# First-layer products of two of four batches from split operands instead of whole fp32, and the tail's buffers laid on earlier ones

## What was changed

Batches 0 and 1 keep whole fp32 in the first layer. For batches 2 and 3 the three products of the first layer are made from split operands in three passes. That needs high and low parts of the adjacency, of both weight halves (once each), and of the activations `h1`, `h1t` and `aht` (once per batch). The separate fp32 buffers `pt_w`, `w2h_w`, `ot_w`, `ff_w`, `h1t` and `aht` go, and their names are laid on whole buffers whose contents are dead by then. Bank numbers, the order of the heads, and the lists of all four engines are set anew.

```diff
+        ad_s = split("ad", [P, NT, N])
+        wij_s = split("wij", [P, 2, DT, D])
-        h1t = sb("h1t", [P, DT, N])
+        h1t_s = split("h1t", [P, DT, N])
+        h1_s = split("h1", [P, NT, D])
-        aht = sb("aht", [P, DT, N])
+        aht_s = split("aht", [P, DT, N])
-        pt_w, w2h_w = sb("pt_w", [P, NT, N]), sb("w2h_w", [P, NT, D])
-        ot_w, ff_w = sb("ot_w", [P, DT, N]), sb("ff_w", [P, DT, N])
+        h1t_w, aht_w, ot_w, ff_w, pt_w, w2h_w = y, yg, h_f, hs, wij[:, 0], wij[:, 1]
-        HEAD_ORDER = [[3, 1, 0, 2], [0, 2, 3, 1], [2, 3, 1, 0], [3, 2, 1, 0]]
+        HEAD_ORDER = [[3, 1, 2, 0], [3, 1, 2, 0], [1, 2, 3, 0], [3, 0, 1, 2]]
+        WHOLE_FIRST = 2
...
             # TensorE; own_products and neighbour_products are changed in the same way
             def gathered(b):
-                pe.wait_ge(ad_full, 1)
-                pe.wait_ge(h_full, NT * (b + 1))
+                whole = b < WHOLE_FIRST
+                if whole:
+                    pe.wait_ge(ad_full, 1)
+                    pe.wait_ge(h_full, NT * (b + 1))
+                else:
+                    pe.wait_ge(ad_lo_mask, AD_LO)
+                    pe.wait_ge(h1_hi, b + 1 - WHOLE_FIRST)
                 outs = [(tiles(BANK_AH[b])[:, f, :], f == 0,
-                         [(h_f[:, j, f * P:(f + 1) * P], adj_f[:, j, :]) for j in range(NT)]) for f in range(DT)]
-                whole_products(outs).then_inc(ah_psum, 1)
+                         [(h_f[:, j, f * P:(f + 1) * P], adj_f[:, j, :]) if whole else
+                          (parts(h1_s, slice(None), j, slice(f * P, (f + 1) * P)),
+                           parts(ad_s, slice(None), j, slice(None))) for j in range(NT)]) for f in range(DT)]
+                (whole_products(outs) if whole else products(outs, "lhs", h1_lo, b + 1 - WHOLE_FIRST)).then_inc(ah_psum, 1)
...
             # GpSimd, new
+            def wij_low(f):
+                low(wij_s[1][:, f], wij[:, f], wij_s[0][:, f], wij_hi, f + 1, wij_lo)
+            def h1_low(b):
+                pool.wait_ge(ah_psum, b)
+                pool.wait_ge(h_full, NT * (b + 1))
+                low(h1_s[1][:, :, :], h_f[:, :, :], h1_s[0][:, :, :], h1_hi, b + 1 - WHOLE_FIRST, h1_lo)
...
             # ScalarE, new (wij_high(f) likewise; h1t_high and aht_high take the place of keep_h1t and keep_aht)
+            def adjacency_high():
+                act.wait_ge(adj_in, 16)
+                nc.scalar.activation(ad_s[0][:, :, :], adj_i, ACT.Copy).then_inc(ad_hi, 1)
+            def h1_high(b):
+                act.wait_ge(ah_psum, b)
+                act.wait_ge(h_full, NT * (b + 1))
+                nc.scalar.activation(h1_s[0][:, :, :], h_f[:, :, :], ACT.Relu).then_inc(h1_hi, 1)
...
             # VectorE, new (adjacency_low and aht_low likewise)
+            def h1t_low(b):
+                dve.wait_ge(x1_psum, b)
+                keep_low(h1t_s[1][:, :, :], tiles(BANK_H1T[b]), h1t_s[0][:, :, :], h1t_hi, b + 1, h1t_lo)
...
             # GpSimd's list, early part
-            x_plus_bias(0)
+            x_plus_bias(1)
             rstd_1(2)
+            wij_low(0)
+            rstd_2(0)
             wv_low(0)
-            rstd_2(0)
+            h1_low(2)
+            wv_low(1)
+            wij_low(1)
             rstd_1(3)
...
             # TensorE's list, end (cut)
-            turn_out(2)
-            layer2(2, 3)
-            layer2(1, 3)
-            layer2(0, 3)
+            layer2(0, 3)
+            layer2(1, 3)
+            layer2(2, 3)
+            turn_out(2)
             rows_of(2, 3)
             ffn_hidden(2)
             turn_p(4, 3)
             turn_p(4, 4)
...
             # VectorE's list, end (cut)
             ffn_residual(1)
             statistics_3(1)
-            times_gamma(1)
-            output(1)
-            out_low(2)
             keep_f12_2(3)
             masked(2, 3)
             masked(2, 4)
             maxima_last(3)
+            out_low(2)
             maxima_last(4)
+            times_gamma(1)
             hidden(2)
+            output(1)
             inverse(4, 3)
+            hidden_low(2)
             inverse(4, 4)
```

More of the change, by code:

```diff
@@ L491, in own_products @@
             def own_products(b):
-                pe.wait_ge(wij_in[0], 16)
-                pe.wait_ge(h1t_kept, b + 1)
-                outs = [(tiles(BANK_X1[b])[:, i, :], i == 0,
-                         [(h1t[:, f, i * P:(i + 1) * P], wij[:, 0, f, :]) for f in range(DT)]) for i in range(NT)]
-                whole_products(outs, ends=False)
-            def neighbour_products(b):
-                pe.wait_ge(wij_in[1], 16)
-                pe.wait_ge(aht_kept, b + 1)
+                whole = b < WHOLE_FIRST
+                if whole:
+                    pe.wait_ge(wij_in[0], 16)
+                else:
+                    pe.wait_ge(wij_lo, 1)
+                pe.wait_ge(h1t_hi, b + 1)
+                outs = [(tiles(BANK_X1[b])[:, i, :], i == 0,
+                         [(h1t_w[:, f, i * P:(i + 1) * P], wij[:, 0, f, :]) if whole else
+                          (parts(h1t_s, slice(None), f, slice(i * P, (i + 1) * P)),
+                           parts(wij_s, slice(None), 0, f, slice(None))) for f in range(DT)]) for i in range(NT)]
+                if whole:
+                    whole_products(outs, ends=False)
+                else:
+                    products(outs, "lhs", h1t_lo, b + 1 - WHOLE_FIRST, ends=False)
+            def neighbour_products(b):
+                whole = b < WHOLE_FIRST
+                if whole:
+                    pe.wait_ge(wij_in[1], 16)
+                else:
+                    pe.wait_ge(wij_lo, 2)
+                pe.wait_ge(aht_hi, b + 1)
                 outs = [(tiles(BANK_X1[b])[:, i, :], False,
-                         [(aht[:, f, i * P:(i + 1) * P], wij[:, 1, f, :]) for f in range(DT)]) for i in range(NT)]
-                whole_products(outs).then_inc(x1_psum, 1)
+                         [(aht_w[:, f, i * P:(i + 1) * P], wij[:, 1, f, :]) if whole else
+                          (parts(aht_s, slice(None), f, slice(i * P, (i + 1) * P)),
+                           parts(wij_s, slice(None), 1, f, slice(None))) for f in range(DT)]) for i in range(NT)]
+                (whole_products(outs) if whole else products(outs, "lhs", aht_lo, b + 1 - WHOLE_FIRST)).then_inc(x1_psum, 1)
             def turn_h2(b):
@@ L630, in _ @@
             pe.wait_ge(columns1_ready, 3)
-            turn_h1(2)
-            pe.wait_ge(x1_ready, 1)
-            pe.wait_ge(deg_b_ready, 2)
             features(2, 0)
+            features(1, 0)
+            pe.wait_ge(h1t_lo, 1)
             features(0, 0)
[L636 to L640, removed]
+            own_products(2)
+            pe.wait_ge(aht_lo, 1)
             rows_of(0, 0)
@@ L642, in _ @@
             pe.wait_ge(wh_lo[2], 1)
+            turn_h2(1)
             rows_of(1, 0)
+            neighbour_products(2)
+            pe.wait_ge(z_ready[0], 1)
             gathered(3)
-            pe.wait_ge(z_ready[0], 1)
-            own_products(2)
-            neighbour_products(2)
             pe.wait_ge(z_ready[1], 1)
             turn_h1(3)
+            pe.wait_ge(wh_lo[1], 1)
+            features(0, 1)
+            own_products(3)
+            rows_of(0, 1)
+            neighbour_products(3)
@@ L650, in _ @@
+            pe.wait_ge(x1_ready, 3)
+            rows_of(1, 1)
+            turn_p(1, 0)
             pe.wait_ge(wh_lo[0], 1)
-            features(0, 1)
+            features(1, 1)
+            pe.wait_ge(z_ready[0], 2)
             turn_p(2, 0)
[L653 to L659, removed]
-            head_out(2, 0)
-            head_out(1, 0)
@@ L662, in _ @@
[L662 to L666, removed]
+            pe.wait_ge(x1_ready, 4)
+            head_out(1, 0)
+            pe.wait_ge(z_ready[1], 2)
+            turn_p(0, 0)
+            turn_p(3, 0)
+            pe.wait_ge(pt_lo[2], 1)
+            head_out(2, 0)
+            pe.wait_ge(hh_ready[1], 1)
             head_out(3, 0)
-            pe.wait_ge(hh_ready[1], 1)
-            turn_p(0, 0)
@@ L670, in _ @@
-            neighbour_products(3)
+            pe.wait_ge(pt_lo[0], 1)
+            features(2, 1)
+            pe.wait_ge(hh_ready[2], 1)
+            turn_h2(2)
             pe.wait_ge(wh_lo[1], 2)
-            features(2, 1)
+            head_out(0, 0)
             pe.wait_ge(hh_ready[3], 1)
[L674 to L678, removed]
             features(0, 2)
-            pe.wait_ge(hh_ready[0], 1)
@@ L681, in _ @@
-            turn_p(2, 1)
             pe.wait_ge(wh_lo[2], 2)
             layer2(3, 0)
+            layer2(1, 0)
+            rows_of(0, 2)
+            pe.wait_ge(hh_ready[0], 1)
+            turn_p(1, 1)
+            layer2(2, 0)
             pe.wait_ge(wh_lo[0], 2)
-            rows_of(0, 2)
-            layer2(1, 0)
+            rows_of(1, 2)
+            layer2(0, 0)
             turn_p(0, 1)
-            pe.wait_ge(pt_lo[1], 2)
+            pe.wait_ge(z_ready[0], 3)
```

(329 more changed lines are left out.)

400 lines of the change are left out of this document (179 added, 221 removed).

## The program it belongs to

```python
# x: (32, 256, 256) fp32; adj: (256, 256) int32, about one entry in 16 is 1
h = relu(layernorm(x))
deg = adj.sum(1)
x = x + deg * (h @ Wi.T + b) + adj @ (h @ Wj.T)          # first layer
h = relu(layernorm(x))
# second layer: four attention heads and an output head, on the same adjacency
Wh = h @ W_heads; e = leaky(f1[:, None] + f2[None, :]); attn = softmax(where(adj > 0, e, -1e9))
h = elu(attn @ Wh)                                        # per head, then concatenated
out = elu(the same attention with W_out on h)
y = relu(out @ w1 + b1) @ w2 + b2 + out
x = x + layernorm(y) * gamma + beta
```

## The kernel as it stood

| | |
|---|---|
| time, median of 3 runs | 148.83 us (148.79 to 148.84) |
| the profiled execution: its own time / span of its slowest core | 148.66 us / 146.9 us |
| spans of the eight cores | 145.4 to 146.9 us |
| mean granted TensorE clock of the cores | 0.985 to 0.997 |
| busy in the span: PE / DVE / ACT / POOL | 94% / 83% / 74% / 34% |
| chain that ended last, by engine | PE 86%, DVE 6%, issue 3%, ACT 2%, POOL 1% |

### One profiled run, no edit

How to read it: one execution, slowest core, us unless ns; L and a number is a source line. 1 busy time by engine, 2 the same in 40 slices (tenths; PEclk the granted TensorE clock), 3 DMA queues, 4 the chain that set the end, 5 groups by cost and what they waited for, 6 DMA issues and landing times.

```text
span 146.9 us, 3188 instructions; the slowest of 8 cores (145.4 to 146.9 us)
## 1 busy us (share of the span) xinstructions
PE 137.8 (94%) x972; PEld 127.2 (87%) x972; DVE 121.3 (83%) x405; ACT 108.4 (74%) x259; POOL 50.4 (34%) x52
## 2 busy tenths in 40 slices
PE   6999999999999999999999999999999999979920
PEld 2387888998999999999999999999999999958710
DVE  2247699999989997998498999979988999974982
ACT  4236968799989999788999549989969984073500
POOL 2104786232087036430793030330202430503630
PEclk9999999999999999999999999999999999999995
DMA  5789994000000000000000000000020000020022
GB/s 100 210 236 317 250 196 94 0 2 0 0 4 2 0 0 4 2 0 0 0 4 2 0 4 0 0 2 7 0 74 0 4 0 0 0 71 4 0 71 74
DMA packets 6707, 6.38 MB, mean 43 GB/s; under 512 B 801, under 2 KB 6562, under 8 KB 6690
## 3 DMA queue, kind: packets, MB, share of 16 engines
q1 hardware_dynamic: 6690, 6.17, 15.6%
HBM read 5.12 MB, written 1.05 MB: 42 GB/s over the span
## 4 chain that ended last, share of the span: by engine, by line
PE 86%; DVE 6%; issue 3%; ACT 2%; POOL 1%; POOLq 1%; DVEq 0%; ACTq 0%
PE bank L431 36%; PE bank L440 18%; PE bank L571 12%; PE bank L449 10%; PE bank L456 5%; PE bank L530 3%; PE bank L474 1%; DVE x_all L1478 1%; POOL ob L365 1%; DVE y_yg L1454 1%; POOL rs L285 1%; POOLq L34 1%; ACT ff_h L979 1%; ACT p_all L941 0%; DVE ff_lo L1179 0%
## 5 line engine op out<-in xcount | busy, mean ns | idle before, releaser
L907 ACT ACTIVATE p_all<-z_all,negm 128x256 f32<-128x256 f32 x40 | 19.9, 506 | 0.0
L358 POOL TENSOR_TENSOR p_all<-p_all,rinv 128x512 f32<-128x512 f32 x7 | 7.9, 1126 | 30.7 <-DVE rinv L1349 30.7
L896 ACT ACTIVATE z_all<-z_all,f 128x256 f32<-128x256 f32 x40 | 17.5, 504 | 1.1 <-DVE m L1323 1.1
L1323 DVE CUSTOM_DVE_ANT_0 z_all<-bank,mask 128x256 f32<-128x256 f32 x40 | 14.6, 419 | 3.0 <-PE bank L530 2.8
L923 ACT ACTIVATE pt_hi<-bank 128x512 fp32r<-128x512 f32 x17 | 10.1, 596 | 5.4 <-PE bank L449 5.4
L431 PE MATMUL bank<-pt_hi,wh_hi 128*128 128x256 f32 x64 | 13.9, 298 | 0.0
L571 PE MATMUL bank<-wo_hi,ht_hi 128*128 128x258 f32 x64 | 13.6, 294 | 0.0
L449 PE MATMUL bank<-ident,p_all 128*128 128x128 f32 x80 | 12.2, 273 | 0.9 <-ACT p_all L907 0.8
L571 PE MATMUL bank<-wo_lo,ht_hi 128*128 128x258 f32 x64 | 12.9, 282 | 0.0
L431 PE MATMUL bank<-pt_hi,wh_lo 128*128 128x256 f32 x64 | 12.7, 279 | 0.0
L365 POOL TENSOR_TENSOR ob<-hh_all,b_r 128x512 f32<-128x512 f32 (+1 forms) x5 | 5.3, 1068 | 20.6 <-DVE hh_all L1386 12.3
(11 more groups left out here) (144 smaller groups left out, 398.4 us busy)
## 6 DMA issues: line engine op xcount, KB each, us to landing
z_all<-in_L_gnn_W_heads_dram SPq DMA_DIRECT2D x4, 256.0 KB, 7.8
hh_all<-in_L_gnn_W_out_dram SPq DMA_DIRECT2D x1, 1024.0 KB, 10.2
x_all<-in_x_dram SPq DMA_DIRECT2D x3, 256.0 KB, 6.4
out_dram<-x_all SPq DMA_DIRECT2D x3, 256.0 KB, 2.2
wij<-in_L_gnn_W_t_dram SPq DMA_DIRECT2D x2, 256.0 KB, 4.5
w_f<-in_L_gnn_w_dram SPq DMA_DIRECT2D x2, 256.0 KB, 7.5
x_all<-in_x_dram SPq DMA_DIRECT2D x2, 128.0 KB, 2.1
p_all<-in_adj_t_dram SPq DMA_DIRECT2D x1, 256.0 KB, 4.2
```

The source lines that it names most:

```text
L896: nc.scalar.activation(z[h][:, i, :], z[h][:, i, :], ACT.Prelu, bias=f1, alpha=SLOPE).then_inc(leaky_ready[h], 1)
L907: last = nc.scalar.activation(p[h][:, i, :], z[h][:, i, :], ACT.Exp, bias=m, accum_out=rsum[h][:, b, i, :])
L1323: last = nc.vector.tensor_tensor_reduce(z[h][:, i, :], tiles(BANK_ROWS[k][b])[:, h % 2, :], mask[:, i, :], 1.0, -3e38, ALU.add, ALU.max, m ...
```

## Forecast, written ahead of the run

TensorE was taken to bound the kernel where the change acts. Products -1.8, output turn -0.4, stalls +0.3 and tail +0.5 summed to -1.4 us, so 147.4 us, range 146.2 to 149.0.

## Timing with the edit

The kernel now needs 0.9% less time.

| | before | after |
|---|---|---|
| time, median | 148.84 us (148.79 to 149.63, 4 runs) | 147.28 us (146.94 to 147.94, 4 runs) |
| ratio after / before | | 0.991, 95% interval 0.9881 to 0.994 |
| profiled execution: its own time / span of its slowest core | 148.66 / 146.9 us | 146.98 / 145.2 us |
| busy PE / DVE / ACT / POOL | 137.8 / 121.3 / 108.4 / 50.4 us | 135.9 / 121.5 / 115.0 / 53.2 us |

The kernel became 0.9% faster: 1.3 us by the ratio, 1.56 us by the two medians. TensorE's busy time fell by 1.9 us, and ScalarE took on 6.6 us. VectorE's total hardly moved: the new low parts stand in place of work that went to the other two.

The account below looks back on a forecast made before the run.

Parts of the forecast that it names:

- The term of 1.8 us: First layer, dense part of TensorE: six products change from whole to split, 0.30 us less each, 1.8 us less in all.
- New waits of 0 to 0.5 us on TensorE, by the added parts: At features, 25 us: two new low parts precede GpSimd's second one of the head weights; just in time, stalls 0 to 0.5 us.
- VectorE would get about 3 us more: Added low parts on VectorE, about 0.6 us each: the adjacency once, two per batch, together about 3 us.
- The turn of the output behind layer2, up to 0.4 us: Moving the turn of the output behind layer2 was claimed to gain up to 0.4 us.
- VectorE's three steps moved behind that copy: Tail: behind the second-layer columns' copy, letting it follow TensorE forward; standing before the last softmax's inverses gives back 0.3 to 0.7 us.
- The sum: All terms together: -1.8 - 0.4 + 0.3 + 0.5 = -1.4 us, so 147.4 us.
- The other side, starved TensorE and 149.5 us: Low parts starve TensorE before 50 us (1.5 us), VectorE's moved steps lengthen the tail (1 us); slower by over 0.2%: 0.12.

## Looking back

### Why the prediction was right, and which terms missed

**The main cause.** Six products of the first layer moved from whole fp32 (8 instructions in the profile, 1.73 us) to three passes over split operands (12 instructions, 1.42 to 1.50 us), and TensorE had been busy practically without a gap from its first product to 128 us. Both halves of that were forecast and both hold. With the new lists kept and all batches whole, the kernel took 149.19 us, a ratio of 1.0006 (0.9974 to 1.0038) to the kernel before; with the split it took 147.28 us, a ratio of 0.991. With the parts made as in the changed kernel but these six products left whole, it took 149.81 us, a ratio of 1.0067 (1.0043 to 1.0091). Within the new lists the split is the whole gain, and the lists by themselves bring none that these intervals can tell; but the split needs them, as the last point shows.

**The term of 1.8 us** (six times 0.30 us; read from three whole products that were taken for those of one batch, and are of two, with the same size) was slightly too large. In the timeline of the changed kernel the products follow at 1.42 to 1.50 us, with a little lost at the change from a transpose to a product. At about 1.47 us, six of them save 6 x 0.26 = 1.6 us; the version with all batches whole was 1.65 us longer in the stretch that holds them, comparing the cores that waited least.

**New waits of 0 to 0.5 us on TensorE, by the added parts.** The size holds on half of the cores only: 0.32 us on four, 0.64 us on two, 0.7 us on one and 0.9 us on one. The profiled slowest core, with 0.64 us, lies outside the forecast. The place was wrong. GpSimd's second low part of the head weights, named as the tightest, ended at 23.8 us, and features began at 24.14 us without waiting. The wait stood at 20.05 us, for ScalarE's copy of the gathered features, which now queues behind the two steps that prepare batch 2. On two cores a second one came at 31.73 us: ScalarE's copy of a feed-forward weight had been put so early that it waited 0.74 us for the last load.

**VectorE would get about 3 us more.** It got 0.2 us more in total (121.3 to 121.5 us), because the new lists hand other steps to the other two engines: ScalarE rose from 108.4 to 115.0 us and GpSimd from 50.4 to 53.2 us.

**The turn of the output behind layer2, up to 0.4 us.** This was mis-sized. That turn stood ahead of `rows_of(2, 3)` before as well, so its 0.44 us of work saves nothing. What it does is fill the 0.26 us for which TensorE had waited for the copy of the columns. The products that read the turned output now wait 0.71 us for its copy, which the forecast left out; it cost little, as TensorE had waited 0.78 us for the softmax just behind them before and now waits 0.16 us.

**VectorE's three steps moved behind that copy.** This held: VectorE now waits 0.69 us for TensorE there, where before its own work ended only as TensorE's did, so that by the traces a shorter TensorE list alone would have run into it; no run tried that. The end gave back 0.15 us (9.79 to 9.94 us from `rows_of(2, 3)` to the last product), less than the forecast 0.3 to 0.7 us, and by the traces for another reason: not the inverses, but the low part of the output, which stands between the two halves' maxima, set the second half's softmax back by 0.24 us (its turn started 3.13 us after the rows before, and 3.37 us after the change).

**The sum** for the four cores with the shortest waits: -1.6 for the products, -0.26 for the filled gap, +0.32 for the new wait, +0.15 for the end, -1.4 us. That it equals the sum of the forecast, and that the forecast of 147.4 us came within 0.12 us of the median of 147.28 us, is partly luck: 0.2 us too much gain for the products and 0.14 us for the turn were set off by 0.35 us too much loss for the end. Outside this sum, the time behind the last product fell from 8.42 to 8.08 us at the median of the cores, all of it in the issue and the transfer of the last output; it was not in the forecast, and its cause stays open.

**The other side, starved TensorE and 149.5 us,** did not happen with these lists, but starved TensorE is real. With the same split put into the old lists, at places where the inputs were ready, the kernel took 160.2 us. A step of VectorE on two elements per partition took 2.31 us instead of 0.15 us beside a GpSimd operation, and moving that step ahead of one low part brought the time to 155.3 us. Moving four of the added steps from GpSimd to VectorE as well gave 155.9 us, no further gain. What makes up the rest over the kernel before stays open.

### What to carry to other kernels

Where TensorE has no gaps, whole fp32 products against split ones is a matter of counting its time: here 0.26 us each, and the price must be found on the other engines. Price that by where the parts go, not by their sum: making the same parts cost about 0.9 us in one set of lists, and in another set the kernel lost over 11 us in spite of the shorter products. Before a step is added to VectorE, see which of GpSimd's operations the steps behind it will now run beside.

### What the runs showed of the hardware

On the profiled cores, VectorE instructions with both inputs in SBUF that started during a GpSimd operation on 512 or 1024 elements per partition did not finish before it: two elements per partition took 2.31 us (0.15 us elsewhere) beside a `wv_lo` that ended 0.03 us earlier, and a column step with both inputs in SBUF took 2.41 us instead of 0.41 us beside `wo_lo`. Beside a GpSimd operation on two elements per partition, in the kernel before, such a column step took its usual 0.42 us. Where VectorE's low part `h_lo` was under way first, GpSimd's `wv_lo` was the longer one, 2.80 us against 2.37 us. Steps that read one input from PSUM were not stretched (0.41 us beside the same kind of GpSimd operation). The Trainium skill, page "SBUF — State Buffer", section "SBUF: two separate sides", says that VectorE and GpSimd share one port pair as an exclusive lock for a whole instruction, and that a VectorE operation with two SBUF inputs contends for it with a GpSimd operation that reads SBUF; the traces here agree, with the numbers above. Timeline of VectorE in the version with old lists and one step moved (the first reads PSUM beside GpSimd's `wv_lo`, the second has both inputs in SBUF and runs beside `wo_lo`):

```profile
22.93 0.41 DVE L1277 CUSTOM_DVE_ANT_0 p_all<-z_all,bank 128x256 f32<-128x256 f32 x1
...
36.24 2.41 DVE L1302 CUSTOM_DVE_ANT_0 p_all<-hh_all,a_o 128x256 f32<-128x256 f32 x1
```

GpSimd in that kernel:

```profile
22.08 2.84 POOL L298 TENSOR_TENSOR wv_lo<-z_all,wv_hi 128x1024 fp32r<-128x1024 f32 x1
...
35.95 2.43 POOL L298 TENSOR_TENSOR wo_lo<-hh_all,wo_hi 128x1024 fp32r<-128x1024 f32 x1 [4.21 <-ACT wo_hi L890]
```
